# A three-layer edge-attention kernel: the one-hot matrices of each attention batch are made on VectorE instead of being stored and loaded

**Profiler page.** How to read it: one execution, slowest core, us unless ns; L and a number is a source line. 1 busy time by engine, 2 the same in 40 slices (tenths; PEclk the granted TensorE clock), 3 DMA queues, 4 the chain that set the end, 5 groups by cost and what they waited for, 6 DMA issues and landing times.

```text
span 13573.4 us, 163493 instructions
## 1 busy us (share of the span) xinstructions
PE 7269.6 (54%) x31719; PEld 5474.1 (40%) x31719; DVE 6720.8 (50%) x21354; ACT 1435.4 (11%) x4017; POOL 7944.6 (59%) x8233
## 2 busy tenths in 40 slices
PE   0000664577567887788867888444434434443443
PEld 0000664466435664366533665233333333333332
DVE  7730664355346674466735676344343343334334
ACT  0010111122220002200021000300010000000000
POOL 0777677777206772077702776277537747774773
PEclk9999776677687777877878777555555555555555
DMA  2000343222276553955648555222232232223224
GB/s 109 1 15 16 122 142 120 70 80 79 58 289 213 176 177 91 361 174 175 181 135 313 172 178 150 75 52 53 50 99 53 52 92 53 52 52 93 52 53 111
DMA packets 675269, 1557.26 MB, mean 115 GB/s; under 512 B 300890, under 2 KB 337438, under 8 KB 645256
## 3 DMA queue, kind: packets, MB, share of 16 engines
q0 software_dynamic: 303392, 635.15, 19.0%
q1 hardware_dynamic: 356648, 837.76, 17.6%
q10 hardware_dynamic: 14976, 81.80, 1.6%
HBM read 1000.52 MB, written 556.74 MB: 115 GB/s over the span
## 4 chain that ended last, share of the span: by engine, by line
POOL 24%; issue 23%; PE 16%; DMA 15%; DVE 15%; ACT 3%; DVEq 2%; SPq 1%; POOLq 0%; ACTq 0%
POOL arena L830 16%; POOL rec_d L824 8%; PE psum L1908 5%; DMA tab_d<-arena 5%; DMA arena<-chtab_d,srcr 3%; PE psum L1884 3%; DVE arena L1262 3%; PE psum L1710 2%; DMA arena<-y_d,arena 1%; DMA arena<-h_d,srcr 1%; PE psum L1704 1%; PE psum L1790 1%; DMA rec_d<-arena 1%; DMA arena<-rec_d 1%; DVEq L1132 1%
## 5 line engine op out<-in xcount | busy, mean ns | idle before, releaser
L830 POOL DMA_INDIRECT arena<-tab_d,idxr x2496 | 2441.0, 978 | 2452.2 <-SPq L672 1641.9
L1790 PE MATMUL psum<-arena 128*128 128x129 f32 x8320 | 2077.1, 427 | 2509.5 <-DMA arena<-chtab_d,srcr 1875.2
L830 POOL DMA_INDIRECT arena<-chtab_d,srcr x2496 | 2357.2, 944 | 1277.0 <-issue 1271.8
L1790 PEld LDWEIGHTS psum<-arena 128*128 128x128 f32 x8320 | 1781.4, 316 | 2787.1 <-issue 2772.4
L1143 DVE TENSOR_TENSOR arena<-arena,psum 128x129 f32 x4160 | 1203.6, 289 | 2343.7 <-PE psum L1790 1896.1
L824 POOL DMA_INDIRECT rec_d<-arena x1568 | 1570.6, 1002 | 892.8 <-issue 490.6
L1884 PE MATMUL psum<-arena 128*128 128x260 f32 x4992 | 1856.0, 531 | 207.6 <-DVE arena L1262 198.1
L1884 PEld LDWEIGHTS psum<-arena 128*128 128x128 f32 x4992 | 1163.5, 256 | 622.1 <-DVE arena L1262 391.2
L1262 DVE TENSOR_TENSOR arena<-arena,psum 128x260 f32 x2496 | 1051.8, 421 | 288.3 <-PE psum L1884 24.1
L830 POOL DMA_INDIRECT arena<-h_d,srcr x832 | 786.4, 945 | 564.3 <-issue 562.1
L830 POOL DMA_INDIRECT arena<-y_d,arena x832 | 786.2, 945 | 263.9 <-issue 199.3
(11 more groups left out here) (281 smaller groups left out, 7934.0 us busy)
## 6 DMA issues: line engine op xcount, KB each, us to landing
tab_d<-arena SPq DMA_DIRECT2D x156, 2080.0 KB, 7.6
arena<-oh_d SPq DMA_DIRECT2D x156, 768.0 KB, 4.8
arena<-ohT_d SPq DMA_DIRECT2D x156, 512.0 KB, 5.5
oh_d<-arena ACTq DMA_DIRECT2D x52, 1024.0 KB
arena<-tab_d,idxr POOLq DMA_INDIRECT x2496
arena<-oh_d SPq DMA_DIRECT2D x156, 256.0 KB, 4.4
arena<-chtab_d,srcr POOLq DMA_INDIRECT x2496
arena<-rec_d SPq DMA_DIRECT2D x212, 132.0 KB
```

The source lines that it names most:

```text
L830: nc.gpsimd.indirect_dma_start(out=dst, out_offset=None, in_=table, in_offset=bass.IndirectOffsetOnAxis(ap=at, axis=0)).then_inc(done, 16)
L1790: mm(bank[2 + t][:, 0:width], onehot[:, g, t, :], src[:, t, 0:width], start=True, stop=True).then_inc(summed, 1)
```

**Starting point.**

| what | value |
|---|---|
| median of three runs | 13584.61 us (13574.91 to 13585.87) |
| the profiled execution, its own time | 13575.19 us |
| its span | 13573.4 us |
| busy, share of the span | PE 54%, PE weight loads 40%, DVE 50%, ACT 11%, POOL 59% |
| DMA | 1557.26 MB, mean 115 GB/s |
| mean granted TensorE clock | 0.681 of full speed |

**Computes.**

```python
for l in range(3):
    ht = jnp.einsum('nd,rdo->nro', h, W_rel[l])          # 16 relations
    h_rel = jax.ops.segment_sum(ht[src, etype], dst, num_segments=n)
    z = (h @ W_gat[l]).reshape(n, H, DH)                 # 4 heads of 32
    el = jnp.sum(z * attn_l[l], axis=-1)
    er = jnp.sum(z * attn_r[l], axis=-1)
    e = jax.nn.leaky_relu(el[src] + er[dst], 0.2)
    m = jax.ops.segment_max(e, dst, num_segments=n)
    ex = jnp.exp(e - m[dst])
    alpha = ex / jax.ops.segment_sum(ex, dst, num_segments=n)[dst]
    h_gat = jax.ops.segment_sum(alpha[:, :, None] * z[src], dst, num_segments=n)
    ...                                                  # fuse, gate, relu
```

**Modification.** VectorE writes the 16 one-hots of the coming batch at three places of its slot, four before the segment scan, four behind it and eight behind the last group of adds of the batch two before. TensorE waits for all 16 ahead of its first product with them. The store of the float32 one-hots in the ordering stage and both loads of them in the layers are gone; there VectorE waits, before it writes a buffer again, for TensorE's turned copies to be evicted instead of for a store. The turned one-hots are stored and loaded as before. The whole diff:

```diff
--- before.py
+++ after.py
@@ -141,7 +141,6 @@
         hT_d = dram("hT_d", [P, NPAD])
         rec0_d = dram("rec0_d", [P * PITCH, K0], I32)
         rec1_d = dram("rec1_d", [P * PITCH, K1], I32)
-        oh_d = dram("oh_d", [NB * P, BODY * P])
         ohT_d = dram("ohT_d", [NB * P, BODY * P], BF16)
         tab_d = dram("tab_d", [NPAD * R, KT])
         er_d = dram("er_d", [NPAD, H])
@@ -360,7 +359,6 @@
         is_oh = sem("is_oh")
         is_tr = sem("is_tr")
         is_cp = sem("is_cp")
-        is_sto = [sem(f"is_sto{u}") for u in range(2)]
         is_stT = [sem(f"is_stT{u}") for u in range(2)]
         is_near = sem("is_near")
         is_edge = sem("is_edge")
@@ -382,8 +380,7 @@
         bnorm = sem("bnorm")
 
         gat1 = [sem(f"gat1_{s}") for s in range(RING)]
-        oh_ld = [sem(f"oh_ld{u}") for u in range(2)]
-        oh_ld3 = [sem(f"oh_ld3{u}") for u in range(2)]
+        oh_made = sem("oh_made")
         ohT_ld = [sem(f"ohT_ld{u}") for u in range(2)]
         weighted = sem("weighted")
         summed1 = sem("summed1")
@@ -632,7 +629,6 @@
             stage(f0_loads, f0_stores)
             stored("F0", 1)
             for u in range(2):
-                sp.wait_ge(is_sto[u], 16 + 16 * (NB // 2))
                 sp.wait_ge(is_stT[u], 16 + 16 * (NB // 2))
 
 
@@ -675,22 +671,11 @@
 
                 def batch_loads(b, m, i):
                     u = m % 2
-                    n3 = BODY - TG
                     if m >= 2:
                         sp.wait_ge(e1p.sem, e1p.after(l * NB + b - 2, "erm"))
                         settle(sp)
                     sp.dma_start(ohT[:, u, :, :].rearrange("p t e -> p (t e)"), ohT_d[bass.ds(b * P, P), :]
                                  ).then_inc(ohT_ld[u], 16)
-                    if m >= 2:
-                        sp.wait_ge(summed1, (l * NB + b - 2) * BODY + n3)
-                        settle(sp)
-                    sp.dma_start(oh[:, u, 0:n3, :].rearrange("p t e -> p (t e)"), oh_d[bass.ds(b * P, P), 0:n3 * P]
-                                 ).then_inc(oh_ld[u], 16)
-                    if m >= 2:
-                        sp.wait_ge(summed1, (l * NB + b - 1) * BODY)
-                        settle(sp)
-                    sp.dma_start(oh[:, u, n3:BODY, :].rearrange("p t e -> p (t e)"),
-                                 oh_d[bass.ds(b * P, P), n3 * P:BODY * P]).then_inc(oh_ld3[u], 16)
 
                 batch_loads(0, 0, 0)
                 batch_loads(1, 1, 0)
@@ -1048,7 +1033,6 @@
             dve.sem_inc(T1td.sem, 2)
             dve.sem_inc(e1d.sem, 4)
             for u in range(2):
-                dve.sem_inc(is_sto[u], 16)
                 dve.sem_inc(is_stT[u], 16)
             dve.sem_inc(is_cp, 2)
 
@@ -1083,7 +1067,7 @@
                 v.tensor_copy(idx[:, bass.ds(b * BODY, BODY)], got[:, :, 0])
                 chain.n = n + b
                 link(v.tensor_copy(low[:, bass.ds(b * BODY, BODY)], got[:, :, 1]))
-                dve.wait_ge(is_sto[u], 16 + (b - u) * 8)
+                dve.wait_ge(is_cp, 2 + (b - u) * GROUPS)
                 for t in range(BODY):
                     ins = v.tensor_scalar(ohs[:, u, t, :], iota[:, :], low[:, bass.ds(b * BODY + t, 1)], None,
                                           ALU.is_equal)
@@ -1320,6 +1304,13 @@
                     c.link(dve, v.tensor_tensor(att[:, :, :], att[:, :, :], erme[:, :, H:2 * H], ALU.subtract))
                     v.tensor_scalar(att[:, :, :], att[:, :, :], 0.0, None, ALU.min).then_inc(e1d.sem, 1)
 
+                def own_one_hots(b, u, lo, hi):
+                    for t in range(lo, hi):
+                        ins = v.tensor_scalar(oh[:, u, t, :], iota[:, :], low[:, bass.ds(b * BODY + t, 1)], None,
+                                              ALU.is_equal)
+                    if hi == BODY:
+                        ins.then_inc(oh_made, 1)
+
                 def slot(b, m, i):
                     rnd = l * NB + b
                     s = m % RING
@@ -1329,9 +1320,12 @@
                         values(pb, pm_, ps, 0)
                     if m > 1:
                         late = windows(1, b - 2, BODY - TG, TG)
+                    own_one_hots(b, m % 2, 0, 4)
                     segments(b)
+                    own_one_hots(b, m % 2, 4, 8)
                     if m > 1:
                         add(b - 2, 3, late)
+                    own_one_hots(b, m % 2, 8, BODY)
                     if m > 0:
                         at = windows(1, pb, 0, BODY - TG)
                         rescale(pb, at)
@@ -1569,8 +1563,6 @@
                     act.wait_ge(is_tr, b * GROUPS + g + 1)
                     s.copy(ohTs[:, u, TG * g:TG * g + TG, :], b4(4 + g % 2)).then_inc(is_cp, 1)
                 act.wait_ge(is_cp, b * GROUPS + GROUPS + 2)
-                act.dma_start(oh_d[bass.ds(b * P, P), :], ohs[:, u, :, :].rearrange("p t e -> p (t e)")
-                              ).then_inc(is_sto[u], 16)
                 act.dma_start(ohT_d[bass.ds(b * P, P), :], ohTs[:, u, :, :].rearrange("p t e -> p (t e)")
                               ).then_inc(is_stT[u], 16)
 
@@ -1899,12 +1891,10 @@
                     nc.tensor.transpose(bank[3][:, 0:TH], segm[:, :], ident[0:TH, 0:TH]).then_inc(e1p.sem, 1)
                     if m > 0:
                         sums_of(b - 1, m - 1, 0)
-                    pe.wait_ge(oh_ld[u], (use_of(l, m, i, 2) + 1) * 16)
+                    pe.wait_ge(oh_made, rnd + 1)
                     pe.wait_ge(e1a.sem, e1a.after(rnd, "static"))
                     pe.wait_ge(e1d.sem, e1d.after(rnd + 1, "mend"))
                     for t in range(BODY):
-                        if t == BODY - TG:
-                            pe.wait_ge(oh_ld3[u], (use_of(l, m, i, 2) + 1) * 16)
                         ins = mm(bank[4][:, t * (H + 1):(t + 1) * (H + 1)], oh[:, u, t, :], mend[:, t, :],
                                  start=True, stop=True)
                     ins.then_inc(e1p.sem, 1)
```

**Predicted.** No engine is full; a chain between VectorE and TensorE sets each slot's length. 13585 us plus 452 (156 slots x 2.9) minus 10 gives about 14030 us, between 13860 and 14250; slower by over 0.2%: 87%.

**Outcome.** Change in run time: +3.3%.

The changed kernel takes 14027.44 us (median; 14014.31 to 14032.06) against 13583.43 us before in the same runs: 444 us more, a ratio of 1.0327, 95% interval 1.0311 to 1.0342. Its profiled execution has a span of 14023.0 us, 449.6 us over that of before.

What follows compares the result with a forecast made beforehand.

Steps and rivals of the forecast that it cites:

- the mechanism: In the attention slots, 16 one-hots ahead of `mend` lengthen the VectorE-TensorE chain, 23.0 us between writes of `mend`; 2.9 us a slot.
- The one-hots' own duration: On VectorE ahead of `mend`, 16 one-hots a slot take 3.23 us, as measured in the ordering stage.
- The discount for TensorE's trailing sums: At low clock, TensorE finished its eight sum products 0.73 us after `mend` was ready, hiding that much; 2.9 us a slot counted.
- What it removes is worth little: 160 MB less to load frees no wait in the layers; 10 us off for each layer's start and the store.
- The way to the other side: In the slots, full TensorE clock returns about 4 us each, over the 3.2 added: near 13450 us; faster by over 0.2%: 9%.

**Why the prediction was right, and where it was not.**

**The main cause.** The kernel is 444 us slower because VectorE writes 16 one-hots in each of 156 slots at a point where the whole slot waits for it. In the three attention loops VectorE's busy time grew by 479.9 us, 3.14 us a slot, and the loops by 456.8 us. With the same one-hots, the same transfers and a third buffer, but the one-hots put where VectorE waits for TensorE anyway, the kernel took 13720 us, 308 us less; with that buffer and the one-hots at their old places 14028 us. So about seven tenths of the price is the place. The rest is what overhangs VectorE's wait, less what the removed transfers give back.

**TensorE's clock is a part of it.** The products with `mend` (the segment maxima that VectorE hands to TensorE) took 718 us in the loops before, 854 us in the changed kernel and 675 us with the one-hots moved. With the one-hots at their old places and six more products put ahead of these, they took 680 us and the kernel 13921 us, 107 us less. So about a quarter of the price, and a third of what the place made, is clock that TensorE lost behind VectorE's one-hots.

**The forecast of the time, 14030 us against 14027 measured, and the mechanism.** Right: the one-hots stand ahead of `mend`, on the chain that goes to and fro between VectorE and TensorE. **The one-hots' own duration**, forecast at 3.23 us a slot from the ordering stage, was 3.14. That the sum came out within 3 us is luck: the terms below cancel.

**The discount for TensorE's trailing sums was too large.** The prediction took 0.3 us a slot off, some 50 us, because TensorE, at a low clock, was not ready for `mend` at once. In the 156 slots before, TensorE began its products with `mend` more than 0.1 us late only 18 times because of its own work, 13 us in all. What lowered and raised the price were other terms. The gap in which VectorE loads its window numbers closed under the one-hots, from 38 to 9 us a layer, 0.6 us a slot in favour. VectorE's waits for TensorE's trailing sums went from 21 us to none, and its waits ahead of the segment scan from 7 us to none. The waits once per turn of the loop fell from 70.0 to 59.1 us. Against these, the wait for TensorE's products with `mend` grew by 102 us, 0.65 us a slot.

**"What it removes is worth little", 10 us, failed.** Without any one-hots, removing store and loads gave 42 us. With store and loads kept and the one-hots made beside them, the kernel took 14140 us, 112 us more than with them removed. The prediction said that TensorE never began its products behind a load of one-hots. In the slots that it looked at that was so. But in the last slot but one of each layer TensorE waited 7.2, 9.9 and 7.1 us for such a load, and VectorE for TensorE. The rest of the cost is no wait for a load of one-hots. With the changed kernel as it is and as many bytes copied in DRAM beside it, 1 MB a slot, the loops grew by 63 us, 50 of them in VectorE's "issue" waits (time in which it waited for nothing that the profile shows), and 17 us in waits that go back to late gathers.

That the "issue" waits are waits for instructions behind a jump is a reading and was not tried by itself. The Trainium skill, "Runtime: NRT & Kernel Launch", section "Instruction fetch mechanics", says that a taken branch outside the window held makes the engine wait for a DMA fetch of its instructions. The trace agrees in the count: in the loops there are 18 such waits, one between every two turns. Other transfers lengthened them, over the kernel from 54.7 to 77.3 us, which fits a fetch by DMA but does not show it.

**The way to the other side, that the pause gives clock back, went the opposite way.** The mean granted clock of the loops fell, from 0.73 to 0.77 before to 0.70 to 0.72. With six more products of 128 x 128, whose results nobody reads, put into TensorE's pause ahead of the products with `mend`, it rose to 0.75, and the kernel took 107 us less than the changed one with more work done. With the one-hots moved away, the mean clock stayed at 0.72 although the products with `mend` ran as fast as with the pause filled (675 and 680 us), and VectorE waited 30.7 us for them instead of 479.1: the mean clock of a loop alone tells little. The Trainium skill, "TensorE: Matmul & The Clock Gate", section "Part 1: The HAM clock gate", says that the default state is throttled and activity releases it; the run with the filled pause agrees. Whether the six products had to stand in the pause, or would have raised the clock elsewhere too, was not tried.

**What to carry to other kernels.**

Before work is moved to an engine that is "70% busy", find where on its program the idle time lies. Work put ahead of a hand-over cost about its full duration here, and the same work put behind the hand-over, where the engine waits for the answer, only its overhang (the loops grew by 2.99 us a slot against 0.95). To find out which it is, compare the engine's busy and idle time over the same stretch of both kernels. A transfer that nobody waits for can still cost, in the gaps that the profile puts down to "issue". A longer pause ahead of TensorE work on the chain can cost its clock. And before a load is called free, look for its waits over the whole kernel, not in two slots: here one slot in 52 had them.

**What the runs showed of the hardware.**

- Adding work made the kernel faster: six products of 128 x 128 a slot on TensorE, and 107 us less.
- 1 MB copied from DRAM to DRAM in each slot, read by nobody, cost 63 us in loops of 3685 us, at a DMA share that rose only from 0.41 to 0.55. VectorE's busy time did not change (2702 and 2703 us): the transfers did not slow its instructions, they lengthened its idle time.
- Float32 one-hots of 128 x 128 take about 0.2 us each when they follow each other (1.68 us for eight), though one is recorded with 0.29 us: the records overlap, with each other and with their neighbours. The page's mean of 290 ns times 2496 would be 724 us, its busy time is 541.8 us, and VectorE's busy time grew by 480 us in the loops.
- Loads of 256 and 768 KB landed 4.4 and 4.8 us after their issue (medians), but ahead of a layer's last slots one of 256 KB took 14.8 us and one of 768 KB 14.9 us, on the chain.
